# Attention 0 and 2 of an eight-stage model: a third packed buffer, maxima six heads ahead, values by four heads

**Profile.** One profiled execution on the slowest core, in us unless ns is written; L12 is line 12 of the kernel. 1 busy time (PEld: TensorE's weight loads), 2 busy tenths in 40 slices (PEclk: granted clock), 3 DMA queues, 4 the chain that ended last, 5 costly groups with the idle time before them and its releaser, 6 DMA issues.

```text
span 2407.4 us, 31323 instructions
## 1 busy us (share of the span) xinstructions
PE 1881.3 (78%) x10791; PEld 1327.3 (55%) x10792; DVE 1214.7 (50%) x2181; ACT 811.8 (34%) x1752; POOL 242.6 (10%) x234
## 2 busy tenths in 40 slices
PE   2799997279565776527999989999996676399998
PEld 2456554167343454314545447778773444399997
DVE  2434342641799899874443433543446665522221
ACT  1343423022333343213434344212226674122221
POOL 0010100043100000002101000000001000133332
PEclk9899998589687788757999999999998987599999
DMA  7442422312622322005334240000016452542222
GB/s 262 60 62 32 57 27 86 146 36 33 133 31 31 50 38 27 1 10 88 50 44 58 27 195 1 2 2 2 2 46 83 69 69 74 189 136 37 35 36 30
DMA packets 91643, 144.42 MB, mean 60 GB/s; under 512 B 13508, under 2 KB 80588, under 8 KB 88140
## 3 DMA queue, kind: packets, MB, share of 16 engines
q1 hardware_dynamic: 76156, 115.38, 22.1%
q0 software_dynamic: 15360, 27.28, 7.1%
HBM read 75.63 MB, written 27.79 MB: 43 GB/s over the span
## 4 chain that ended last, share of the span: by engine, by line
PE 59%; DVE 17%; DMA 9%; issue 6%; SPq 4%; ACT 4%; DVEq 0%; POOL 0%; POOLq 0%; ACTq 0%
PE ps L822 10%; PE ps L1141 10%; PE ps L1216 6%; PE ps L1227 6%; DMA Qpack<-QP 3%; PE ps L1126 3%; PE ps L866 3%; PE ps L785 3%; PE ps L813 3%; DVE hpart L1821 2%; DVE hsum L1826 2%; DMA Kpack<-pad_rows 2%; SPq L458 2%; PE ps L1061 2%; PE ps L1051 2%
## 5 line engine op out<-in xcount | busy, mean ns | idle before, releaser
L822 PE MATMUL ps<-pT,V 128*32 128x256 f32 x1536 | 299.0, 412 | 41.6 <-DVE V L1759 41.6
L1740 DVE TENSOR_REDUCE mx<-ps 128x2 f32<-128x512 f32 x256 | 165.8, 687 | 168.8 <-PE ps L788 92.3
L1338 ACT ACTIVATE pT<-ps 128x512 f32<-128x512 f32 x256 | 150.6, 597 | 242.5 <-PE ps L816 140.2
L813 PE MATMUL ps<-Qpack,Kpack 99*128 99x256 bf16 (+1 forms) x768 | 167.3, 288 | 40.9 <-ACT pT L1343 16.7
L822 PEld LDWEIGHTS ps<-pT,V 128*32 128x32 f32 x1536 | 104.9, 113 | 164.7 <-issue 63.2
L1216 PEld LDWEIGHTS ps<-xgT,XNT 128*128 128x128 f32 x1280 | 150.5, 194 | 2.0
L1216 PE MATMUL ps<-xgT,XNT 128*128 128x128 f32 x1280 | 150.6, 277 | 0.0
L1227 PE MATMUL ps<-w,mid 128*128 x640 | 144.6, 379 | 0.0
L785 PE MATMUL ps<-Kpack,Qpack 97*128 97x256 bf16 x512 | 108.5, 288 | 39.8 <-DMA Kpack<-pad_rows 22.3
L1343 ACT ACTIVATE pT<-ps,nmax 128x256 f32<-128x256 f32 x256 | 118.3, 498 | 56.5 <-DVE nmax L1750 55.6
L813 PEld LDWEIGHTS ps<-Qpack,Kpack 99*128 99x128 bf16 (+1 forms) x768 | 69.5, 101 | 122.7 <-ACT pT L1338 42.8
(11 more groups left out here) (302 smaller groups left out, 3421.4 us busy)
## 6 DMA issues: line engine op xcount, KB each, us to landing
Qpack<-QP SPq DMA_DIRECT2D x192, 128.0 KB, 6.9
w<-in_w SPq DMA_DIRECT2D x16, 1024.0 KB, 6.8
Kpack<-KP POOLq DMA_DIRECT2D x96, 128.0 KB, 5.3
Kpack<-KP SPq DMA_DIRECT2D x96, 128.0 KB, 4.2
ctxT<-in_ctxT SPq DMA_DIRECT2D x32, 256.0 KB, 6.5
h<-h_rows SPq DMA_DIRECT2D x2, 4096.0 KB, 22.3
wd<-in_wd SPq DMA_DIRECT2D x4, 1536.0 KB, 14.7
xn_rows<-xn SPq DMA_DIRECT2D x16, 256.0 KB, 2.8
```

What stands on the lines that cost most here:

```text
L813: mm = pe.matmul(A[h % ring][:, t], Kpack[par][0:rows, h, t * P:(t + 1) * P], Qpack[par][0:rows, h], start=True, stop=L != 0)
L822: mm = pe.matmul(O[c // 2][r0:r0 + VW, c % 2], V[par][:, t, h], weights[:, t], start=t == 0, stop=t == ST - 1)
L1338: act.activation(pT[h % 4][:], A[h % 2][:], ACT.Exp).then_inc(s["exp_done"], 1)
L1740: dve.tensor_reduce(mx[:, :, h], A[2 + h % 2][:], AX.X, ALU.max).then_inc(s["smax_done"], 1)
```

**Timings so far.**

| | us |
|---|---|
| median of 3 executions | 2403.32 (2402.26 to 2408.95) |
| the profiled execution's own time | 2409.12 |
| span of its profile | 2407.4 |

**Computes.**

```python
# attention 0 and 2, for each of 8 batches (S = 256 queries and keys, H = 16 heads, 16 channels a head)
x = x + tanh(g_xattn[L]) * attention(layernorm(x), ctx, ctx)
Q, K, V = query @ wq + bq, key @ wk + bk, value @ wv + bv    # no biases in attention 0
logit = einsum('bhqd,bhkd->bhqk', Q, K) / sqrt(16)
logit = where(mask, -inf, logit)       # attention 0: a 256 x 256 mask; attention 2: one row of keys a batch
out = einsum('bhqk,bhkd->bhqd', softmax(logit, axis=-1), V) @ wo + bo
```

**Patch.** In attentions 0 and 2 the packed queries and keys have three buffers and the context four, so that batch b+2 is packed in slot b. The slot's order changes on each engine. TensorE starts a slot with six maxima of batch b+1 (and the last four heads' values of batch b-1 between them), keeps the maxima six heads ahead of the scores, computes the values four heads at a time, and projects keys and queries of batch b+3 late in the slot. ScalarE splits keys and queries of batch b+2 at the head of the slot ahead of the exponentials, which now write eight buffers in turn and not four. VectorE starts the maxima at once and does its other work between them. The outputs are turned in P0 and P1 and no more in A[2:4]. The loops over batches of these two attentions are unrolled. The work itself (matmuls, exponentials, reductions, bytes packed) is the same, except for the constant rows of the third buffer.

```diff
...
@@ -40,6 +40,7 @@
 NEG_EXP = -3e38
 INV_SQRT = 1.0 / DH ** 0.5
 SOFTMAX_KEYS = (0, 2)
+PACK_RING, CTX_RING = 3, 4
 E0, NG0, F0 = 8, 4, 682
 FT0 = -(-F0 // P)
 FL0 = F0 - (FT0 - 1) * P
...
@@ -155,12 +156,17 @@
         pT = [sb(f"pT{i}", [P, ST, S], F32, pt_ctx) for i in range(8)]
         pt_ctx.close()
         probs = sb("probs", [P, ST, H, S], F32, att)
+        third_ctx = ExitStack()
+        Qpack.append(sb("Qpack2", [P, H, S], BF16, third_ctx))
+        Kpack.append(sb("Kpack2", [P, H, S], BF16, third_ctx))
+        third_ctx.close()
         M2 = sb("M2", [P, 2, 2, S], F32, att)
...
+                def packs_keys(b):
+                    j = b % PACK_RING
+                    sp.wait_ge(s["q_split"], 8 * i + b + 1)
+                    if b >= PACK_RING:
+                        sp.wait_ge(s["st_ps"], 16 * (8 * s_order[L] + b - PACK_RING + 1))
+                    queries_out(b, j)
+                    if L == 2:
+                        sp.dma_start(Kpack[j][MASK_ROW:MASK_ROW + 1],
+                                     pad_dram[b:b + 1, :].unsqueeze(1).to_broadcast([1, H, S])).then_inc(pack[j], 16)
+                def max_rows(b):
+                    sp.wait_ge(s["m_lo"], 8 * m_order[L] + b + 1)
+                    for row_ in range(2):
+                        sp.dma_start(Qpack[b % PACK_RING][MAX_ROW + row_:MAX_ROW + row_ + 1], MR[:, row_]).then_inc(s["mrow"], 16)
+                def slot_keys(b):
+                    if exists(b + 2):
+                        packs_keys(b + 2)
+                    if exists(b + CTX_RING):
+                        sp.wait_ge(s["v_psum"], 8 * i + b + 1)
+                        load_ctx(b + CTX_RING, b % CTX_RING)
                     if exists(b + 1):
-                        max_rows(b + 1, 1 - par)
-                slots(sp, slot)
+                        max_rows(b + 1)
+                if L in SOFTMAX_KEYS:
+                    for b in range(2):
+                        packs_keys(b)
+                        load_ctx(b + 2, b + 2)
+                    max_rows(0)
+                    slots_keys(slot_keys)
+                else:
+                    packs(0, 0)
+                    slots(sp, slot)
...
+                def pack_batch(b):
+                    j = b % PACK_RING
+                    pool.wait_ge(s["k_split"], 8 * i + b + 1)
+                    if b >= PACK_RING:
+                        pool.wait_ge(s["st_ps"], 16 * (8 * s_order[L] + b - PACK_RING + 1))
+                    pack_keys(pool, j, b % 2, pack_k[j])
                 if L in SOFTMAX_KEYS:
-                    pool.wait_ge(s["k_split"], 8 * i + 1)
-                    pool.wait_ge(s["pack_rows"], 64 * (m_order[L] + 1))
-                    pack_keys(pool, 0, pack_k[0])
+                    pool.wait_ge(s["pack_rows"], 32 * PACK_RING * (m_order[L] + 1))
+                    pack_batch(0)
                 if L != 0:
...
@@ -759,9 +799,12 @@
                 def value_product(b, par, t, c):
                     if (t, c) == (0, 0):
-                        pe.wait_ge(s["q_evac"], 8 * i + b + 1)
-                        if keys and not (isinstance(b, int) and b == 0):
-                            pe.wait_ge(s["m_lo"], 8 * m_order[L] + b)
+                        if keys and b > 1:
+                            pe.wait_ge(s["on_norm"], 8 * m_order[L] + b - 1)
+                        elif keys and b == 1:
+                            pe.wait_ge(s["q_evac"], 8 * i + 3)
+                        else:
+                            pe.wait_ge(s["q_evac"], 8 * i + b + 1)
                     mm = pe.matmul(P0[:, t], ctxT[par][:, c, t * P:(t + 1) * P], wv[:, c], start=c == 0, stop=c == KC - 1)
                     if (t, c) == (ST - 1, KC - 1):
                         mm.then_inc(s["v_psum"], 1)
...
@@ -823,26 +863,34 @@
                                        start=t == 0, stop=t == ST - 1)
                     mm.then_inc(done, 1)
-                def values(b, par, h):
+                def values(b, par, c):
                     if keys:
-                        if h == 0 and L == 0:
+                        if c == 0 and L == 0:
                             pe.wait_ge(s["v_copied"], 8 * i + b + 1)
-                        elif h == 0:
+                        elif c == 0:
                             pe.wait_ge(s["v_ready"], v_before + b + 1)
-                        pe.wait_ge(s["exp_done"], 16 * (8 * s_order[L] + b) + h + 1)
+                        pe.wait_ge(s["exp_done"], 16 * (8 * s_order[L] + b) + GROUP * (c + 1))
                     else:
-                        if h == 0:
+                        if c == 0:
                             wait(pe, s["on_ready"], 8 * i + b)
-                        if h % GROUP == 0:
-                            pe.wait_ge(s["vs_ready"], 4 * b + h // GROUP + 1)
-                    weighted(b, par, h, pT[h % (4 if keys else 8)], s["av_done"])
+                        pe.wait_ge(s["vs_ready"], 4 * b + c + 1)
+                    for h in range(GROUP * c, GROUP * (c + 1)):
+                        weighted(b, par, h, pT[h % 8], s["av_done"])
                 def output_turn(b):
...
@@ -924,35 +974,55 @@
                     pe.wait_ge(s["mask_ready"], 1)
                 if keys:
                     for h in range(H):
-                        smax(0, 0, 0, h)
+                        smax(0, h)
                     max_turn(0)
-                def slot_keys(b, par, v):
-                    before = exists(b - 1)
-                    if exists(b + 2):
-                        proj_k(b + 2, par, v + 1)
-                    if exists(b + 1):
-                        proj_v(b + 1, 1 - par)
+                    proj_k(2, 2, 0)
+                    proj_q(2)
+                def slot_keys(b):
+                    before, nearer, later = exists(b - 1), exists(b + 1), exists(b + 3)
+                    par = b % 2
+                    def score(h):
+                        scores(b, b % PACK_RING, 0, h)
+                    def maximum(h):
+                        if nearer:
+                            smax(b + 1, h)
+                    maximum(0)
+                    maximum(1)
+                    if before:
+                        values(b - 1, 1 - par, CH - 1)
+                    for h in range(2, 6):
+                        maximum(h)
                     if before:
                         output_turn(b - 1)
-                    for h in range(H):
-                        scores(b, par, v, h)
-                        if h >= 2:
-                            values(b, par, h - 2)
+                    for h in range(10):
+                        score(h)
+                        maximum(h + 6)
                         if h == 3 and before:
                             output_back(b - 1)
-                        if h == 7 and before:
-                            output(b - 1)
-                        if 6 <= h < 6 + H // 2 and exists(b + 1):
-                            for k in range(2):
-                                smax(b + 1, 1 - par, v + par, 2 * (h - 6) + k)
-                        if h == 7 and exists(b + 2):
-                            proj_q(b + 2)
-                    if exists(b + 1):
+                        if h == 5:
+                            values(b, par, 0)
+                            if before:
+                                output(b - 1)
+                        if h == 7 and nearer:
+                            proj_v(b + 1, (b + 1) % CTX_RING)
+                    values(b, par, 1)
+                    score(10)
+                    if nearer:
                         max_turn(b + 1)
-                    for h in range(H - 2, H):
-                        values(b, par, h)
+                    if later:
+                        proj_k(b + 3, (b + 3) % CTX_RING, (b + 3) // CTX_RING)
+                    score(11)
+                    score(12)
+                    if later:
+                        proj_q(b + 3)
+                    score(13)
+                    values(b, par, 2)
+                    score(14)
+                    score(15)
                 def slot1(b, par, v):
...
@@ -1324,18 +1400,17 @@
                     act.wait_ge(s["q_r1"], 8 * i + b + 1)
                     act.activation(QP[par][:, 1], qr[:], ACT.Copy).then_inc(s["q_mid"], 1)
-                def max_part(b, par, v):
+                def max_part(b):
                     act.wait_ge(s["mT_ps"], 8 * m_order[L] + b + 1)
-                    if not (isinstance(b, int) and b == 0):
-                        act.wait_ge(mrow[1 - par], 32 * (4 * m_order[L] + v + par))
+                    wait(act, s["mrow"], 32 * (8 * m_order[L] + b))
                     act.activation(MR[:, 0], P0[0:H, 0], ACT.Copy, scale=-1.0).then_inc(s["m_hi"], 1)
                 def exps(b, h):
                     q = 16 * (8 * s_order[L] + b) + h
                     if keys:
                         act.wait_ge(s["st_ps"], q + 1)
...
```

(145 more changed lines are left out.)

87 lines of the change are left out of this document (47 added, 40 removed).

**Effect.** New time over old: 0.935, so faster.

The kernel after takes 2249.94 us (median of 4, 2245.05 to 2251.64) against 2405.81 us of the kernel before (median of 4): a ratio of 0.935, 95% interval 0.933 to 0.937, so 156 us less. The forecast was 2288 us, in a range of 2255 to 2325 us: the direction held, the size was too small.

A forecast was written before the change was run, and what follows sets the result against it. The prediction took TensorE as the limit in attention 0, and engines waiting in turns in attention 2. It summed 2403 - 58 (attention 0) - 61 (attention 2) + 4 (extra start) = 2288 us, 8 times in 10 between 2255 and 2325 us.

The forecast's parts named there:

- the bound (TensorE in attention 0): Attention 0: TensorE is the limit, busy for 39.6 of 40 us at full clock; VectorE 16.4, ScalarE 15.6.
- the price of a head alone: Values' matmuls in attention 0, one head at a time: 0.98 us of TensorE a head.
- the price in a group from attention 3: Values of four heads together in four column groups, as attention 3 already does: 0.29 to 0.33 us a head.
- 10.7 us of TensorE freed a slot: Values four heads together: (0.98 - 0.31) x 16 = 10.7 us of TensorE saved a slot over 16 heads.
- the packing's landing: Attention 2: a packing takes 8 to 10 us to land and holds some slots up; the third buffer removes this.
- 3 to 4 us a slot given back for gaps: Attention 0: 3 to 4 us lost to ScalarE's splitting, maxima waiting for two banks, and a clock below 1.00.
- slots of 32.5 us: Attention 0: slot of about 32.5 us, 7.2 less than before, 58 us saved over eight.
- Slots of 27.5 us: Attention 2: slot of 27.5 us, 7.6 less than before, 61 us saved over eight.
- TensorE's 22 us: Attention 2: TensorE would need some 22 us a slot, VectorE and ScalarE 16 to 17, waiting for each other.
- the third buffer's constant rows and the two early projections: Ahead of the first slot: the constant rows and two projections cost some 4 us.
- The forecast's case for no gain: Both attentions: convoy keeps slots at 40 and 35 us, 2407 us in all; chance within 0.3% 0.02, slower 0.02.

**Why the time fell by 156 us and not by the 115 us forecast.**

**The main cause.** TensorE filled the slots of attention 0 (busy for 39.6 of 40 us before), and two fifths of that were the values, one head after another at about 1 us each (16 x 0.98 = 15.7 us). Four heads whose outputs lie in four groups of 32 PSUM partitions take 1.09 us together. With only this taken back, all buffers and the new order kept, the kernel took 2416 us, slightly slower than before (2405 us), where the kernel after takes 2250 us. In the old order with three packed buffers the same step is worth 136 us (2373 us with one head at a time, 2237 us with four). The Trainium skill, in "TensorEngine Tiling (Array Packing)", section Key Properties, states that different tiles of the array can load weights and multiply in parallel; this trace agrees, with 1.05 us for one head, 1.06 for two and 1.09 for four.

**The second half of the cause is the third packed buffer, and it counts because of the first.** With four heads' values at a time alone, the kernel before took 2343 us: TensorE had less to do and then waited about 4 us at the first maximum of a batch for packed queries that were still landing, in slots of 36.0 and 35.0 us (attention 0 and 2). With one head's values at a time and the third packed buffer, in the order of the kernel before (with it a fourth context buffer, eight exponential buffers and unrolled loops) it took 2373 us. With both the third buffer and four heads at a time, in that order, it took 2237 us, 74 us less than the two gains add up to. While TensorE was full, a landing of 8 to 10 us was hidden behind its work; once a slot had 11 us less work, part of it was not. The clock went with it: 0.93 granted in attention 0 with those gaps, 1.00 without them. Of the 6.7 us a slot that the third buffer then takes off attention 0, 3.9 us are the waits for the packing and 2.9 us are TensorE's busy time for the same matmuls, 31.1 us a slot at 0.93 and 28.2 us at 1.00. The Trainium skill, in "TensorE: Matmul & The Clock Gate", section Loop structure matters more than you think, says that a loop whose matmuls wait for DMA runs at a lowered clock while one that overlaps them stays fast; the trace agrees, with these two clocks, though the gaps and the clock were not varied apart.

**What the forecast had right.** It took the bound (TensorE in attention 0), the price of a head alone (0.98 us), and the price in a group from attention 3, 0.29 to 0.33 us; attention 2 gave 0.31 and attention 0, at full clock, 0.27. So it had 10.7 us of TensorE freed a slot, and 16 x (0.98 - 0.27) = 11.4 us is what the trace of after gives. It named the packing's landing and that the third buffer takes it off the path.

**The step that failed: 3 to 4 us a slot given back for gaps.** The forecast expected ScalarE's splitting at the head of a slot, maxima that wait for two banks, and a lowered clock to cost that much in attention 0, so slots of 32.5 us. Measured: 29.0 us, at a granted clock of 1.00. TensorE in the same stretch, before and after:

```profile
core 0: us, PE busy (x) PEld busy (x) DVE busy (x) ACT busy (x) POOL busy (x), PEclk, DMA share, GB/s
140.00:260.00 120.00, 118.25 (x713) 72.19 (x712) 49.27 (x90) 46.21 (x90) 9.41 (x18) 1.00 0.33 46
```

```profile
core 0: us, PE busy (x) PEld busy (x) DVE busy (x) ACT busy (x) POOL busy (x), PEclk, DMA share, GB/s
140.00:260.00 120.00, 114.97 (x1005) 85.97 (x1003) 67.48 (x124) 62.63 (x125) 12.56 (x24) 1.00 0.44 59
```

With slots of 40.1 and 29.0 us, TensorE was idle for 0.6 us a slot before and 1.2 us after: 0.6 us were given back, and not 3.5. The only waits of its matmuls in this stretch of after were for the row maxima:

```profile
PE ps L825 <- DVE mx L1818: 4.9, 13, 0.6
```

Of the three causes of gaps that the forecast gave, only the waits for maxima show, and the clock did not fall in attention 0. The freed time came through nearly whole: 40.1 - 29.0 = 11.1 us a slot, 89 us over eight, and 94 us with the ends of the stage, where 58 were forecast. The give-back accounts for (3.5 - 0.6) x 8 = 23 of these 36 us.

**A smaller miss in attention 2.** Slots of 27.5 us were forecast and 27.3 measured, but the slot before was 36.4 us by the distance of one event a batch, not the 35.1 us that the forecast got by counting matmul records in a window (attention 0: 40.1, not 39.7). The first and last slots gained more than the middle ones: the distances at the two ends of attention 2 fell from 35.7 and 34.4 us to 23.5 and 21.7 us. Together 76 us, where 61 were forecast. That 27.5 came so close is in part luck: TensorE's 22 us were worked out, and the 5.5 us on top came from no measured wait. In the kernel after TensorE was busy for 109.6 of 130 us (1050 to 1180 us, granted clock 0.95), so 23.0 us a slot, and idle for 4.3, most of it in waits for row maxima.

**The smaller terms.** The forecast put the third buffer's constant rows and the two early projections at 4 us. The first exponential of attention 0 came 1.9 us later than before (94.8 against 92.9 us), and that of attention 2 1.0 us later, counted from the last residual of attention 0: 2.9 us together. No share of the gain was given to the order of the work, and that held. With the old order on all three compute engines, four heads' values at a time and three buffers the kernel took 2237 us, and the last residuals of its attentions started within 4 us of those of the kernel after (311.8 and 1233.1 us against 307.8 and 1234.1 us). With one head's values at a time and three buffers the new order even cost 43 us (2416 against 2373 us). So the maxima six heads ahead and the turned outputs in other banks bring no gain once the other two parts are there.

**A term that was missing.** 15 us were lost in feed-forward 2, whose code is unchanged: from the last residual of attention 2 to the first column maximum of attention 3 it took 422.6 us instead of 407.3. TensorE stands there three times for about 3 us before the first matmul of the second hidden layer. The profile puts two of these waits (6.1 us) down to "issue", so to nothing that it shows, and the third (2.8 us) to VectorE's split of the layer's input. In the two other variants with the new order it names that split for all three (7.8 and 7.2 us); in the four kernels with the old order no wait of these matmuls is above 1.4 us. The granted clock was 0.93 over 1475 to 1575 us, where before no window between 1447 and 1780 us was below 0.96. From the last residual of attention 2 to the first exponential of attention 3 the three kernels with the new order took 419 to 423 us, and the four with the old order 408 to 412 us: 408 and 409 us with loops, 411 and 412 us with the loops of the attentions unrolled. Unrolled code alone thus does not account for it. Why VectorE comes later behind the new order was not tried and stays open.

**The other side.** The forecast's case for no gain, a convoy of splits and exponentials that keeps the slots at 40 and 35 us, did not come in the kernel after. With the new order such slots came in two ways. With one head's values at a time they were 42.2 and 36.6 us, with TensorE idle for only 1.7 us a slot in attention 0, so that its work set them and no convoy. With the third buffer taken away they were 46.3 and 44.2 us, and 2454 us in all, since slots then began with a wait of up to 15.3 us for packed queries.

**What to carry to other kernels.**

Find out what several small matmuls cost together before counting their costs alone: matmuls whose outputs lie in different groups of 32 PSUM partitions are worth placing back to back, and the price is in the trace wherever some stage already does it. When an engine that was full loses over a quarter of its work, list what its work was hiding, here a DMA landing of 8 to 10 us, and take that off the path in the same change: either part alone gave 62 or 32 us, both gave 168. What is given back "for gaps" should be read off a wait in the trace; where no row shows the wait, a third of the freed time, as the forecast here gave back, is a guess.

**What was not expected of the hardware.**

- At the full clock four heads' values cost 1.09 us and one head's 1.05 us: a further head in another group of 32 columns costs hundredths of a microsecond (a factor of 4 x 1.05 / 1.09 = 3.9).
- In attention 0 the granted clock stayed 1.00 (2.4 GHz) through slots whose longest wait was 0.6 us, and also with one wait of 1.6 us a slot (new order, one head's values at a time). It was 0.93 over 150 us that held four waits of about 4 us for the packing, so part of that stretch ran at the lower level of 1.2 GHz.
- A stage whose code is the same ran 7 to 15 us longer behind another order of the attention ahead of it. TensorE waited up to 3.1 us at a time there, in some cases for VectorE's split and in some for nothing that the profile names.
